# A four-layer convolution kernel on one core: layer 2 rewritten with 32-row tiles, and half of its context transfers on GpSimd's queue

## The chip, the core and the metric

The kernel runs on one core of one Trainium2 chip. Its engines are TensorE (PE, with PEld for its weight loads), VectorE (DVE), ScalarE (ACT), GpSimd (POOL) and SyncE (SP); each has its own list of instructions, and they meet through semaphores. SP, ACT and POOL can issue DMA transfers. The metric is the device time of one execution in microseconds (us), the median over runs; lower is better.

## The reference

The input `x` is 16 images of 32 x 32 points with 32 channels. Four layers run in turn, each as `x = x + layer(_gn(x))`, where `_gn` with 32 groups normalises each channel of each image. Layer 0 is a linear attention, layer 1 a deformable convolution, layer 3 a gated recurrence over a Fourier-domain kernel. The change is in layer 2, a focal modulation:

```python
y = jnp.einsum('bhwc,cd->bhwd', x, Wf) + bf
q, ctx, gates = y[..., :C], y[..., C:2 * C], y[..., 2 * C:]
ctx_all = jnp.zeros_like(ctx)
for l, k in enumerate((k0, k1, k2)):             # 3x3, 5x5, 7x7, one filter a channel
    ctx = gelu(dwconv_same(ctx, k))
    ctx_all = ctx_all + ctx * gates[..., l:l + 1]
ctx_global = gelu(jnp.mean(ctx, axis=(1, 2), keepdims=True))
ctx_all = ctx_all + ctx_global * gates[..., 3:]
x_out = q * (jnp.einsum('bhwc,cd->bhwd', ctx_all, Wh) + bh)
mu, var = mean and variance of x_out over the channels
x_out = (x_out - mu) * jax.lax.rsqrt(var + 1e-3) * gamma + beta
return jnp.einsum('bhwc,cd->bhwd', x_out, Wp) + bp
```

## The kernel before

All data is float32 and stays in SBUF. `x` is held as [128, 4, 1024]: four quadrants of 32 partitions (one image of a group of four each, its 32 channels on the partitions), four groups `g`, 1024 points. Each layer is a block in which every engine's program is written out by hand, and a block ends when all engines have reached its end. Engines run their lists in order, so what is written first is done first.

Layer 1 (from line 470) ends with the sum of its last convolution rows (L749), added to `x` by DVE (L915). `layer2` calls two blocks.

`layer2_context` (from L979) takes the statistics of `x` on DVE (L32, L35) and their root on POOL (L1041, L1043), normalises (`xn`, L1158) and projects on PE: `q` (L1068, copied to `qv` by ACT, L1119) and, with the 32 points of an image row as stationary matrix, the context and the gates (L1074), which come out with the image column `w` on the partitions. PE also makes the two Fourier fields of layer 3 there (L1059, copied by ACT, L1108). A convolution over `w` is then a product with a banded 32 x 32 matrix, one for each channel and row offset. Before, four channels stand on the 128 partitions at once, so the matrix `tz` is 128 x 128 with four 32 x 32 blocks on its diagonal. It is built on the chip: POOL zeroes it (L1044), 32 DMAs load the bands (L1025), and POOL, ACT and DVE copy them onto the diagonal (L1036). 8 channel groups x 3, 5 or 7 row offsets give 120 matmuls of 128 x 128 by up to 512 columns (L1095; each float32 matmul is two records in the trace). After each group ACT applies the gelu (L1140), DVE multiplies by the gate (L1210), adds into `acc` (L1215) and for the third filter sums over rows (L1217). The mean's gelu times its gate is added last (L1223, L1226). `keep_warm` (L43) is PE work without a result, at the end of a block.

`layer2_modulate` (from L1229) turns `acc` back to channels on the partitions: 32 transposes (L1288), ACT copies to `acct` (L1348), and 16 DMAs from SBUF to SBUF into `accq` (`to_channels`, L1267), 8 issued by SP, 8 by ACT. Then, for 8 units of 512 columns: `wh` (L1303), times `q` (DVE, L1387), centring (L1310), square (ACT, L1357), variance (L1315); root and reciprocal (L1361, L1393, on 16 partitions), spreading back (L1324, L1373), the last projection (L1329), and the sum into `x` (L1404, L1407). Layer 3 starts when the moves of `x` (SP, L1431) have landed.

## Time and profile before

| | us |
|---|---|
| median of 3 runs (lowest, highest) | 872.71 (872.16, 875.23) |
| the profiled execution, its own time | 875.76 |
| span of its trace | 873.8 |
| PE busy, share of the span | 696.0 (80%) |
| DVE busy | 587.6 (67%) |
| ACT busy | 384.7 (44%) |
| POOL busy | 273.9 (31%) |
| layer 2, from the last sum of layer 1 (475.0) to its own last sum (721.0) | 246.0 |

The profiled execution took 3.05 us more than the median; 1.96 us of it lie outside the span. A sum made on the trace is carried to the median with the factor 872.71 / 875.76. Busy shares are means over stages with different limits, so the reading goes by stretches: which engine is busy throughout in a stretch, and what each wait there ended on.

### The profile page before, as it was taken

How to read it: one execution, taken by the hardware profiler on the slowest of the kernel's cores; microseconds unless marked ns; L12 is line 12 of the kernel's file. 1: busy time of each engine (PE TensorE's matmuls, PEld its weight loads, DVE VectorE, ACT ScalarE, POOL GpSimd, SP SyncE). 2: the span in 40 equal slices, each digit the busy share in tenths (PEclk: the TensorE clock that was granted, in tenths of full speed). 3: DMA queues.
4: the chain of work that ended last, by engine and by line, in shares of the span. 5: the costliest groups of instructions: out<-in, count | busy, mean ns of one | idle time of the engine just before them, and what ended most of it. 6: DMA issues, size and time to landing. Idle time of an engine off the chain costs nothing. (4 is left out here: it accounts for less than half of the span.)

```text
span 873.8 us, 18355 instructions
## 1 busy us (share of the span) xinstructions
PE 696.0 (80%) x8078; PEld 306.2 (35%) x8078; DVE 587.6 (67%) x507; ACT 384.7 (44%) x407; POOL 273.9 (31%) x151
## 2 busy tenths in 40 slices
...
GB/s 161 1 2 3 3 2 4 140 257 194 218 216 208 221 224 218 222 224 213 204 207 57 44 39 62 1 0 1 0 0 96 1 84 109 0 0 0 54 43 96
DMA packets 42570, 83.68 MB, mean 96 GB/s; under 512 B 23035, under 2 KB 26582, under 8 KB 42143
## 3 DMA queue, kind: packets, MB, share of 16 engines
...
q10 hardware_dynamic: 384, 1.05, 0.6%
q8 instruction: 58, 0.95, 0.5%
...
## 5 line engine op out<-in xcount | busy, mean ns | idle before, releaser
L654 POOL TENSOR_SCALAR l_ramp<-l_ramp 128x1024 f32<-128x1024 f32 x64 | 178.9, 2799 | 65.4 <-ACT l_ramp L811 65.4
L908 DVE SCALAR_TENSOR_TENSOR l_prod<-l_ramp,psum 128x2048 f32<-128x2048 f32 x64 | 146.3, 2286 | 26.4 <-PE psum L738 14.7
L1095 PE MATMUL psum<-l2a_context,l2a_tz 128*128 128x496 f32 (+3 forms) x240 | 101.5, 586 | 15.2 <-DVE l2a_tz L1036 15.2
L738 PE MATMUL psum<-l_ramp,l_xs 32*32 32x512 f32 x2048 | 76.4, 619 | 31.3 <-DVE l_prod L908 25.9
L824 ACT ACTIVATE l_ramp<-l_ramp,l_shift 128x1536 f32<-128x1536 f32 x64 | 100.3, 1568 | 0.0
L900 DVE TENSOR_SCALAR l_ramp<-psum 128x1024 f32<-128x1024 f32 x64 | 78.0, 1218 | 8.5 <-PE psum L709 8.5
L811 ACT ACTIVATE l_ramp<-psum 128x1024 f32<-128x1024 f32 x64 | 65.5, 1024 | 37.8 <-PE psum L717 37.8
L1095 PEld LDWEIGHTS psum<-l2a_context,l2a_tz 128*128 128x128 f32 x240 | 46.3, 193 | 69.8 <-issue 54.4
L749 PE MATMUL psum<-l_prod,l_rsum 128*32 128x512 f32 x512 | 67.7, 605 | 1.5 <-DVE l_prod L908 1.5
L1517 POOL MEMSET l_half_one<- 128x1 f32 x1 | 0.1, 100 | 186.1 <-POOLq L975 186.1
L1140 ACT ACTIVATE l2a_context<-psum 128x512 f32<-128x512 f32 x24 | 14.3, 597 | 83.9 <-PE psum L1095 83.9
L689 PE MATMUL psum<-l_prod,l_wc 32*32 32x512 f32 x1152 | 42.5, 640 | 8.4 <-DVE l_prod L874 8.2
L1537 PE MATMUL psum<-l_xn,l_wg 128*128 128x512 f32 x96 | 43.9, 621 | 5.5 <-DVE l_xn L1667 5.5
L709 PE MATMUL psum<-l_c,l_sel 121*128 121x512 bf16 x128 | 38.5, 383 | 12.2 <-ACT l_ramp L811 12.2
L132 POOL TENSOR_TENSOR l_qs<-l_qs,l_qrec 128x2048 f32<-128x2048 f32 x8 | 29.0, 3642 | 59.7 <-DVE l_qrec L384 59.7
L818 ACT ACTIVATE l_ramp<-psum 128x512 f32<-128x512 f32 x64 | 38.2, 597 | 19.5 <-PE psum L725 19.1
L159 PE MATMUL psum<-l_w,l_xn 32*128 32x128 f32 x512 | 25.1, 349 | 23.4 <-DVE l_qs L373 16.5
L1210 DVE TENSOR_TENSOR l2a_xn<-l2a_context,l2a_gates 128x512 f32<-128x512 f32 x16 | 11.1, 692 | 48.2 <-ACT l2a_context L1140 48.2
L717 PE MATMUL psum<-l_c,l_sel 121*128 121x512 bf16 x128 | 40.4, 399 | 1.0 <-DVE l_ramp L900 1.0
L43 PE MATMUL psum<-c_ident 128*128 128x128 f32 x240 | 34.2, 310 | 7.5 <-DMA c_blocks<-in_const_blocks_dram 3.5
L738 PEld LDWEIGHTS psum<-l_ramp,l_xs 32*32 32x32 f32 x2048 | 17.6, 104 | 60.6 <-issue 58.0
L43 PEld LDWEIGHTS psum<-c_ident 128*128 128x128 f32 x240 | 33.1, 224 | 11.1 <-issue 11.1
...
## 6 DMA issues: line engine op xcount, KB each, us to landing
l_ramp<-l_rows SPq DMA_DIRECT2D x256, 192.0 KB, 4.3
...
```

The lines of the kernel that those rows point to most:

```text
L43: pe.matmul(bank[:, 0:P], const["ident"][:], const["ident"][:], start=True, stop=True)
L654: nc.gpsimd.tensor_scalar(both, both, 1.0, None, ALU.min).then_inc(s["clipped_singles"], 1)
L689: mm = pe.matmul(psum[C * n:C * n + C, q, :], wc[C * q:C * q + C, tap, parity, :], image[:, 16 * half + dy:16 * half + dy + 16, dx:dx + W] ...
L717: mm = pe.matmul(pair_ps[:, j, :], sel1[:, Q * sel + 2 + j, :], coordinate(n, 1), start=True, stop=True)
L738: mm = pe.matmul(sums_ps[C * j:C * j + C, i, :], xs[C * i:C * i + C, g % 2, q, Q * sel + j, :], ramp1[C * i:C * i + C, n % (AHEAD + 1), j, ...
L749: mm = pe.matmul(out_ps[C * q:C * q + C, :], rsum[:, Q * sel + i, :], prod[:, turn % 2, q, i, :], start=first, stop=last)
L811: act.activation(ramp1[:, n % (AHEAD + 1), 2:4, :], pair_ps, ACT.Relu).then_inc(s["half_clipped"], 1)
L824: act.activation(rows, rows, ACT.Relu, bias=shift0[:, 0:1]).then_inc(s["shifted0"], 1)
L900: dve.tensor_scalar(ramp1[:, n % (AHEAD + 1), 0:2, :], pair_ps, 0.0, 1.0, ALU.max, ALU.min)\
L908: dve.scalar_tensor_tensor(prod[:, n // Q % 2, n % Q].rearrange("p i n -> p (i n)"), ramp0[:, n % RING, :], 1.0, sums_ps.rearrange("p i n ...
L1095: mm = pe.matmul(out[:, :, lo:hi], tz[:, cg, ROWS[l] + reach + d, :, :], context[:, l % 2, cg, :, lo + d:hi + d], start=(d == 0), stop=(d ...
L1537: mm = pe.matmul(psum[:, n % 8, :], wg[:, gate, part, to, :], xn[:, part, f, columns(half)], start=(part == 0), stop=(part == 1))
```

## The change

Layer 2 is written anew; layers 0 and 3 keep their code.

- The statistics of `x` for layer 2 and their root move into layer 1's end, and three of its tables are loaded in layer 0.
- `tz` is gone. The bands (`band0` to `band2`) come ready from the host in three DMAs. A convolution matmul is 32 x 32 by up to 512 columns, and 16 of them (4 row quadrants `a` by 4 column quadrants `j`) make one row offset of 16 channels. Two halves of 16 channels are worked on in turn; ACT and DVE take a half (128 x 2048) at a time.
- Where the second filter's result lies turned by quadrant, its product with the gate goes through 16 DMAs from `turned` to `moved` before it is added. The last product of the second half is POOL's.
- The projections run without a loop, and the Fourier fields come after the first of them.
- In `layer2_modulate` half of the 16 transfers are issued by POOL instead of ACT, `modulate` and `centre` use one PSUM bank each, variance, root and reciprocal are laid out on 128 partitions, and the spread back is done for four units at a time.

```diff
+            for g in (G - 1, G):
+                pool.wait_ge(s["stats_after"], g)
+                part = slice(0, G - 1) if g < G else slice(G - 1, G)
+                nc.gpsimd.tensor_scalar(const["rstd"][:, part], const["mv"][:, part, 1], EPS_GN, None, ALU.add)\
+                  .then_inc(s["after_eps"], 1)
+                pool.wait_ge(s["after_eps"], g - G + 2)
+                nc.gpsimd.tensor_tensor(const["rstd"][:, part], const["rstd"][:, part], const["neg_half"][:, part], ALU.pow)
...
+            dve.wait_ge(s["added"], NH * (G - 1))
+            for g in range(G - 1):
+                group_stats(nc, dve, x, g, after[:, g], const["mv"], s["seen_after"], g + 1, s["stats_after"])
+            dve.wait_ge(s["added"], NH * G - 1)
+            nc.vector.bn_stats(after[:, G - 1, 0, :], x[:, G - 1, 0:BANK]).then_inc(s["seen_after"], 1)
             add(TOTAL // (SETS * Q) - 1)
...
+            dve.wait_ge(s["added"], NH * G)
+            nc.vector.bn_stats(after[:, G - 1, 1, :], x[:, G - 1, BANK:N]).then_inc(s["seen_after"], 1)
+            dve.wait_ge(s["seen_after"], G + 1)
+            nc.vector.bn_aggr(const["mv"][:, G - 1, :], after[:, G - 1, :, :]).then_inc(s["stats_after"], 1)
...
-    band = acc[:].rearrange("p b c h -> p (b c h)")[:, 0:CG * TAPS * W].rearrange("p (t w) -> p t w", w=W)
-    tz = sb("tz", [P, CG, TAPS, Q, W])
...
+    bands = [sb(f"band{l}", [P, CG, size, W]) for l, size in enumerate(SIZES)]
+    xn = sb("xn", [P, G, N])
+    even = sb("even", [P, B, CG, H])
+    odd = sb("odd", [P, B, CG, H])
...
+    moved = sb("moved", [P, CG, BH])
+    dft = moved[0:49 * 2, 0:4].rearrange("p c n -> p (c n)").rearrange("p (k n) -> p k n", k=2)
...
-            sp.dma_start(band[col:P:W], w["kpad"][:, :, W - 1 - col:2 * W - 1 - col]).then_inc(s["band_loaded"], 16)
+        for l in range(FOCAL):
+            sp.dma_start(bands[l][:], w[f"band{l}"]).then_inc(band_loaded[l], 16)
...
+        sp.wait_ge(s["gated_done"], 2 * HALVES)
+        sp.wait_ge(s["ab_done"], 8)
+        for r in range(Q):
+            for k in range(Q):
+                sp.dma_start(moved[quadrant(k), r:CG:Q, :], turned[quadrant(r), k:CG:Q, :]).then_inc(s["product_moved"], 16)
...
+        def project(g):
...
+                mm = pe.matmul(psum[:, half, :], wq[:], xn[:, g, half * BANK:(half + 1) * BANK], start=True, stop=True)
...
+        def convolve(l, half):
+
+            source, reach = (even, odd)[l % 2], SIZES[l] // 2
+            if l > 0:
+                pe.wait_ge(s["gelu_done"], HALVES * (l - 1) + half + 1)
+            rows = sorted(range(-reach, reach + 1), key=abs)
+            for d in rows:
+                lo, hi = max(0, -d), min(H, H - d)
+                for j in range(Q):
+                    for a in range(Q):
+                        slot = Q * half + j
+                        out = psum[quadrant(j), Q * half + a, :].rearrange("p (b h) -> p b h", h=H)
+                        mm = pe.matmul(out[:, :, lo:hi], bands[l][quadrant(a), slot, reach + d, :],
+                                       source[quadrant(a), :, slot, lo + d:hi + d], start=(d == 0), stop=(d == rows[-1]))
+            mm.then_inc(s["conv_done"], 1)
+
+        pe.wait_ge(const["later_loaded"], const["later_count"])
+        project(0)
...
+        for g in range(1, G):
+            project(g)
...
+            pe.wait_ge(band_loaded[l], 16)
+            for half in range(HALVES):
+                convolve(l, half)
+                if l == FOCAL - 1:
+                    pe.wait_ge(s["hsum_done"], half + 1)
+                    pe.matmul(psum[:, Q * half, 0:Q * B], const["blocks"][:],
+                              hsum[:, half].rearrange("p b c -> p (b c)"),
+                              start=True, stop=True).then_inc(s["total_done"], 1)
+        keep_warm(pe, psum[:, 1, :], const, 6)
...
+        copy_q(0)
...
+        for l in range(FOCAL - 1):
+            for half in range(HALVES):
+                gelu(l, half)
+        act.wait_ge(s["a_scaled"], 2)
+        for part in range(2):
+            act.activation(mag[:, part, :], ab[:, 0, part, :], ACT.Square).then_inc(s["mag_step"], 1)
+        for half in range(HALVES):
+            gelu(FOCAL - 1, half)
+            gelu_mean(half)
+
+    @block.gpsimd
+    def _(pool):
+        pool.wait_ge(s["global_done"], 2)
+        pool.wait_ge(s["product_moved"], 16 * Q * Q)
+        nc.gpsimd.tensor_tensor(spare, gate(FOCAL), ctx_g[:, 1].unsqueeze(3).broadcast_to([P, B, Q, H]),
+                                ALU.mult).then_inc(s["gated3_done"], 1)
 
...
+            dve.tensor_scalar(xn[:, g, :], x[:, g, :], const["mv"][:, g, 0:1], const["rstd"][:, g:g + 1],
+                              ALU.subtract, ALU.mult).then_inc(s["xn_ready"], 1)
+        dve.wait_ge(const["later_loaded"], const["later_count"])
+        take_context(0)
+        take_context(1)
...
+        take_context(2)
+        take_context(3)
+
+        first_product(0)
+        dve.wait_ge(s["mag_step"], 4)
+        dve.tensor_scalar(mag[:, 0, :], mag[:, 2, :], EPS_MAG, None, ALU.add).then_inc(s["scale_step"], 1)
+        dve.wait_ge(s["scale_step"], 2)
+        dve.reciprocal(mag[:, 1, :], mag[:, 0, :]).then_inc(s["scale_step"], 1)
+        first_product(1)
+        second_product(0)
+        dve.wait_ge(s["scale_step"], 3)
+        dve.scalar_tensor_tensor(mag[:, 0, :], mag[:, 3, :], 0.95, mag[:, 1, :], ALU.mult, ALU.mult)\
+           .then_inc(s["scale_step"], 1)
+        second_product(1)
+        dve.wait_ge(s["ab_copied"], 4)
+        dve.wait_ge(s["scale_step"], 4)
+        for part in range(2):
+            dve.tensor_tensor(ab[:, 0, part, :], ab[:, 0, part, :], mag[:, 0, :], ALU.mult).then_inc(s["a_scaled"], 1)
+        dve.wait_ge(s["mag_step"], 6)
+        dve.tensor_tensor(a2[:], mag[:, 0, :], mag[:, 1, :], ALU.add).then_inc(s["a2_done"], 1)
+
+        sum_rows(0)
+        third_product(0)
+        add(0, gated[:], lambda: dve.wait_ge(s["gated_done"], 5))
+        for half in range(HALVES):
+            add(half, gathered(moved, half), lambda: dve.wait_ge(s["product_moved"], 16 * Q * Q))
         dve.wait_ge(s["global_done"], 1)
-        for cg in range(CG):
-            dve.wait_ge(s["added"], CG * (FOCAL - 1))
-            if cg >= 2:
-                dve.wait_ge(s["added3"], cg - 1)
-            dve.tensor_tensor(gated[:, cg % 2], ctx_g[:, cg, :].unsqueeze(2).broadcast_to([P, B, H]), gates[:, FOCAL],
-                              ALU.mult).then_inc(s["gated3_done"], 1)
-            dve.wait_ge(s["gated3_done"], cg + 1)
-            dve.tensor_tensor(acc[:, :, cg], acc[:, :, cg], gated[:, cg % 2], ALU.add).then_inc(s["added3"], 1)
-
-
-def layer2_modulate(nc, ctx, psum, x, const, acc, qv, tables, early, CG):
+        dve.wait_ge(s["added"], count[0])
+        dve.tensor_tensor(gated[:], gate(FOCAL), ctx_g[:, 0].unsqueeze(3).broadcast_to([P, B, Q, H]),
+                          ALU.mult).then_inc(s["a2_done"], 1)
+        dve.wait_ge(s["a2_done"], 2)
+        dve.tensor_tensor(four(acc, 0), four(acc, 0), gated[:], ALU.add).then_inc(s["added3"], 1)
+        sum_rows(1)
+        third_product(1)
+        add(1, gated[:], lambda: dve.wait_ge(s["gated_done"], 6))
+        add(1, spare, lambda: dve.wait_ge(s["gated3_done"], 1))
...
+    def to_channels(queue, g, quadrants, signal):
 
         queue.wait_ge(s["copied"], H // HB)
         for r in quadrants:
             queue.dma_start(accq[r:P:Q, g, :], acct[C * g:C * g + C, r].rearrange("p h w -> p (h w)"))\
-                 .then_inc(arrived[g], 16)
-
-    def late(n):
-
-        return DEEP + (n + DEEP // 2) % DEEP
+                 .then_inc(signal[g], 16)
...
+    @block.gpsimd
+    def _(pool):
+        for g in range(G):
+            to_channels(pool, g, (2, 3), brought)
...
-        keep_warm(pe, psum[:, 6, :], const, 2)
+        keep_warm(pe, psum[:, 6, :], const, 4)
...
+            if u >= 1:
+                pe.wait_ge(s["xo_done"], u)
+            pe.wait_ge(arrived[g], 16 * 2)
+            pe.wait_ge(brought[g], 16 * 2)
+            pe.matmul(psum[:, MOD, :], wh[:], accq[:, g, BANK * half:BANK * half + BANK], start=True, stop=True)\
               .then_inc(s["mod_done"], 1)
...
-              .then_inc(s["var_done"], 1)
+            for k in range(Q):
+                mm = pe.matmul(psum[C * k:C * k + C, VAR + half, 0:QUART], avg[:, g, :],
+                               sq[:, u % 2, QUART * k:QUART * (k + 1)], start=(g == 0), stop=(g == G - 1))
+            mm.then_inc(s["var_done"], 1)
...
+            pe.matmul(psum[:, OUT + n % G, :], w2[:], xo[:, n, :], start=True, stop=True).then_inc(s["out_done"], 1)
+
+        for u in range(UNITS + 2):
+            if u < UNITS:
+                modulate(u)
+            if 1 <= u <= UNITS:
+                centre(u - 1)
+            if u >= 2:
+                variance(u - 2)
+            if u == G + 3:
+                invert(0)
+        for n in range(G):
             project(n)
-        pe.wait_ge(s["scaled"], UNITS)
-        keep_warm(pe, psum[:, 4, :], const, 4)
+        invert(1)
+        for n in range(G, UNITS):
+            project(n)
+        pe.wait_ge(s["inv_copied"], 2)
+        keep_warm(pe, psum[:, 3, :], const, 4)
...
-        for g in range(G):
-            to_channels(act, g, (2, 3))
...
                 root(0)
+            if u == UNITS - 2:
+                copy_inverse(0)
...
+        copy_inverse(1)
```

Three places of the instruction lists, before and after. On PE, the end of the projections and the first convolution (`l2a_tz` the blocks on the diagonal, `l2_wcg` and `l2a_wcg` the projection's weights, `even` and `odd` the context):

```order
L1062 COMPARE_AND_BRANCH
L1095 MATMUL psum<-l2a_context,l2a_tz 128x512 [waits l2a_q_read,l2a_gates_ready,l2a_ab_copied,l2a_ctx0_ready,l2a_tz_set]
L1095 MATMUL psum<-l2a_context,l2a_tz 128x16x31 x2
L1095 MATMUL psum<-l2a_context,l2a_tz 128x512
L1095 MATMUL psum<-l2a_context,l2a_tz 128x16x31 x2
```

```order
L1094 MATMUL psum<-l2a_even,l2a_band0 32x512 [waits l2a_ab_copied,l2a_q_read,l2a_band_loaded0,l2a_ctx0_ready,l2a_ctx0_read]
L1094 MATMUL psum<-l2a_even,l2a_band0 32x512 x15
L1094 MATMUL psum<-l2a_even,l2a_band0 32x16x31 x32
L1094 MATMUL psum<-l2a_even,l2a_band0 32x512 x16
L1094 MATMUL psum<-l2a_even,l2a_band0 32x16x31 x32
L1094 MATMUL psum<-l2a_odd,l2a_band1 32x512 [waits l2a_gelu_done,l2a_band_loaded1]
```

The wait on the copied blocks (`tz_set`) is gone, and a group of three matmuls has become two groups of 48 small ones. On DVE, the end of the context's sum (`l2a_xn` before holds a product; after it is the POOL product's place):

```order
L1210 TENSOR_TENSOR l2a_xn<-l2a_context,l2a_gates 128x512 [waits l2a_added,l2a_gelu_done]
L1215 TENSOR_TENSOR l_acc<-l_acc,l2a_xn 128x16x32 [waits l2a_added,l2a_gated_done]
L1217 TENSOR_REDUCE l2a_hsum<-l2a_context 128x16
L1223 TENSOR_TENSOR l2a_xn<-l2a_ctx_g,l2a_gates 128x512 [waits l2a_added,l2a_global_done]
L1226 TENSOR_TENSOR l_acc<-l_acc,l2a_xn 128x16x32 [waits l2a_gated3_done]
```

```order
L1223 TENSOR_REDUCE l2a_hsum<-l2a_odd 128x64 [waits l2a_gelu_done]
L1218 TENSOR_TENSOR l2a_gated<-l2a_odd,l2a_gates 128x2048 [waits l2a_gelu_done]
L1231 TENSOR_TENSOR l_acc<-l_acc,l2a_gated 128x16x128 [waits l2a_added,l2a_gated_done]
L1231 TENSOR_TENSOR l_acc<-l_acc,l2a_moved 128x16x128 [waits l2a_added,l2a_product_moved] x2
L1270 TENSOR_TENSOR l2a_gated<-l2a_gates,l2a_ctx_g 128x2048 [waits l2a_added,l2a_global_done]
L1273 TENSOR_TENSOR l_acc<-l_acc,l2a_gated 128x16x128 [waits l2a_a2_done]
L1223 TENSOR_REDUCE l2a_hsum<-l2a_odd 128x64 [waits l2a_gelu_done]
L1218 TENSOR_TENSOR l2a_gated<-l2a_odd,l2a_gates 128x2048 [waits l2a_added3,l2a_gelu_done]
L1231 TENSOR_TENSOR l_acc<-l_acc,l2a_gated 128x16x128 [waits l2a_added,l2a_gated_done]
L1231 TENSOR_TENSOR l_acc<-l_acc,l2a_xn 128x16x128 [waits l2a_added,l2a_gated3_done]
```

The second half's sum over rows (the seventh row) now stands behind two sums that wait for the 16 transfers (`product_moved`). On POOL, from the root of the statistics on:

```order
L1041 TENSOR_SCALAR l2a_rstd<-l2a_mv 128x4 [waits l2a_stats_done]
L1043 TENSOR_TENSOR l2a_rstd<-l2a_rstd,neg_half 128x4 [waits l2a_var_eps]
L1044 MEMSET l2a_tz 128x15360
L1036 COPY l2a_tz<-l_acc 32x120x32 [waits l2a_band_loaded,l2a_tz_zeroed]
L973 UNCONDITIONAL_BRANCH
```

```order
L1171 UNCONDITIONAL_BRANCH [waits barrier_Pool_Activation_PE_DVE_SP_gather]
L1175 TENSOR_TENSOR l2a_xn<-l2a_gates,l2a_ctx_g 128x2048 [waits l2a_product_moved,l2a_global_done]
L994 UNCONDITIONAL_BRANCH
L1332 UNCONDITIONAL_BRANCH [waits barrier_Pool_Activation_PE_DVE_SP_gather]
L1320 DMA l2b_accq<-l2b_acct 32x1024 [waits l2b_copied]
L1320 DMA l2b_accq<-l2b_acct 32x1024
```

The memset and the copy are gone, and one product and eight DMA issues (the last two rows four times) have come.

## Rows read from the trace of the kernel before

**Rows 1.** Stretches: from:to, length, each engine's busy us, granted TensorE clock, DMA share, GB/s.

```profile
450.00:475.00 25.00, 19.40 (x257) 4.35 (x249) 17.52 (x11) 13.92 (x14) 11.05 (x4) 1.00 0.34 81
567.00:603.00 36.00, 36.00 (x89) 16.59 (x88) 15.17 (x22) 6.67 (x10) 0.00 (x0) 1.00 0.00 0
```

**Rows 2.** DVE in order of time: start, length, line, [idle before, what ended it].

```profile
206.84 2.29 DVE L889 TENSOR_TENSOR l_rest<-l_prod,l_split 128x2048 f32<-128x2048 f32 x1 [8.83 <-ACT l_split L801]
...
474.35 0.69 DVE L915 TENSOR_TENSOR x<-psum,x 128x512 f32<-128x512 f32 x1 [3.76 <-PE psum L749]
475.45 1.29 DVE L32 BATCH_NORM_STATS2 l2a_stats<-x 128x6 f32<-128x512 f32 x2 [0.41 <-PEq L478]
...
483.08 13.65 DVE L1158 TENSOR_SCALAR l2a_xn<-x,l2a_mv,l2a_rstd 128x1024 f32 x2 [1.92 <-POOL l2a_rstd L1043]
...
556.57 0.69 DVE L1187 TENSOR_SCALAR l_xr<-l_xr 128x1024 f32<-128x1024 f32 x1
557.29 6.55 DVE L1189 RECIPROCAL l_xr<-l_xr 128x1024 f32<-128x1024 f32 x1
...
720.25 0.75 DVE L1407 SCALAR_TENSOR_TENSOR x<-l2b_out,l2b_shift,x 128x512 f32<-128x512 f32 x1
```

**Rows 3.** POOL in order of time, two stretches.

```profile
207.82 3.95 POOL L654 TENSOR_SCALAR l_ramp<-l_ramp 128x1024 f32<-128x1024 f32 x1 [4.32 <-ACT l_ramp L811]
...
482.57 12.89 POOL L1044 MEMSET l2a_tz<- 128x15360 f32 x1
```

**Rows 4.** PE in order of time, from the Fourier fields to the end of layer 2.

```profile
481.92 9.00 PE L1059 MATMUL psum<-l2a_context,l_kern 98*128 98x512 f32 x16 [4.11 <-DMA l_kern<-in_L_conv_kern_dram]
...
496.15 3.70 PE L1068 MATMUL psum<-l2a_xn,l2a_wq 128*128 128x512 f32 x4 [5.23 <-DVE l2a_xn L1158]
...
504.90 1.98 PE L1068 MATMUL psum<-l2a_xn,l2a_wq 128*128 128x512 f32 x4 [0.30 <-PE psum L1074]
...
510.65 1.13 PE L1074 MATMUL psum<-l2a_wcg,l2a_xn 128*32 128x48 f32 x83 [1.67 <-issue]
...
524.23 3.05 PE L1074 MATMUL psum<-l2a_wcg,l2a_xn 128*32 128x48 f32 x256
542.52 19.92 PE L1095 MATMUL psum<-l2a_context,l2a_tz 128*128 128x512 f32 x41 [15.24 <-DVE l2a_tz L1036]
...
658.94 3.84 PE L1288 MATMUL psum<-c_ident,l_acc 128*128 128x128 f32 x32 [1.31 <-PEq L973]
...
668.85 1.10 PE L1303 MATMUL psum<-l2b_accq,l_wh 128*128 128x512 f32 x2 [2.63 <-DMA l2b_accq<-l2b_acct]
...
679.04 1.12 PE L1303 MATMUL psum<-l2b_accq,l_wh 128*128 128x512 f32 x2
...
681.91 1.13 PE L1303 MATMUL psum<-l2b_accq,l_wh 128*128 128x512 f32 x2
...
720.34 5.99 PE L43 MATMUL psum<-c_ident 128*128 128x128 f32 x32 [0.91 <-DVE l2b_out L1404]
```

**Rows 5.** The page's costliest groups: count | busy, mean ns of one | idle before.

```profile
L1095 PE MATMUL psum<-l2a_context,l2a_tz 128*128 128x496 f32 (+3 forms) x240 | 101.5, 586 | 15.2 <-DVE l2a_tz L1036 15.2
L738 PE MATMUL psum<-l_ramp,l_xs 32*32 32x512 f32 x2048 | 76.4, 619 | 31.3 <-DVE l_prod L908 25.9
L654 POOL TENSOR_SCALAR l_ramp<-l_ramp 128x1024 f32<-128x1024 f32 x64 | 178.9, 2799 | 65.4 <-ACT l_ramp L811 65.4
```

**Rows 6.** Groups of instructions with shapes kept apart: ACT and POOL.

```profile
L310 ACT ACTIVATE l_ke<-psum 128x2048 f32<-128x2048 f32 x8 | 15.0, 1879 | 8.2 <-PE psum L200 8.2
L132 POOL TENSOR_TENSOR l_qs<-l_qs,l_qrec 128x2048 f32<-128x2048 f32 x8 | 29.0, 3642 | 59.7 <-DVE l_qrec L384 59.7
```

**Rows 7.** DMA issues by line: ns min/median/max of one issue, first and last start.

```profile
L1267 ACTq DMA_DIRECT2D l2b_accq<-l2b_acct x8: 567/1020/1862, 663.7 to 671.2; - x8
L1431 SPq DMA_DIRECT2D l_xr<-x x16: 464/548/598, 700.1 to 721.5; - x16
L634 POOL DMA_DIRECT2D l_images<-l_ramp x16: 550/552/1134, 159.4 to 184.0; - x16
```

More of the change, by code:

```diff
@@ L984, in layer2_context @@
     HB = 8
+    NJ = H // HB
+    HALVES = 2
+    BH = B * H
     def sb(name, shape, dt=F32):
@@ L1011, in layer2_context, with quadrant, gate @@
              "global_done gated3_done added3 ab_done ab_copied mag_step scale_step a_scaled a2_done")
     s = {n: sem(n) for n in names.split()}
-    xn_ready, projected = ([sem(f"{n}{a}") for a in range(2)] for n in ("xn_ready", "projected"))
+    band_loaded = [sem(f"band_loaded{l}") for l in range(FOCAL)]
     block = ctx.enter_context(nc.Block())
-    LOADS = 3
+    def quadrant(r):
+        return slice(C * r, C * r + C)
+    def gate(l):
+        return gates[:, l].unsqueeze(2).broadcast_to([P, B, Q, H])
@@ new lines, in take_context @@
+        def take_context(g):
+            for j in range(NJ):
+                dve.wait_ge(s["ctx0_done"], NJ * g + j + 1)
+                rows = psum[:, 2 + j, 0:HB * COLS].rearrange("p (h k) -> p h k", k=COLS)
+                part = rows[:, :, 0:CG * Q].rearrange("p h (q c) -> p c q h", q=Q)
+                bias = bctx.unsqueeze(2).unsqueeze(3).broadcast_to([P, CG, Q, HB])
+                out = even[:, Q * g:Q * g + Q, :, HB * j:HB * j + HB].rearrange("p q c h -> p c q h")
+                dve.tensor_tensor(out, part, bias, ALU.add)\
+                   .then_inc(s["ctx0_ready"], 1)
+                part = rows[:, :, CG * Q:COLS].rearrange("p h (q l) -> p l q h", q=Q)
+                bias = bgate.unsqueeze(2).unsqueeze(3).broadcast_to([P, GATES, Q, HB])
+                dve.tensor_tensor(gates[:, :, Q * g:Q * g + Q, HB * j:HB * j + HB], part, bias, ALU.add)\
+                   .then_inc(s["ctx0_read"], 1)
@@ new lines, in third_product, with sum_rows, add @@
+        def third_product(half):
+            dve.wait_ge(s["gelu_done"], 2 * HALVES + half + 1)
+            if half > 0:
+                dve.wait_ge(s["added3"], 1)
+            dve.tensor_tensor(gated[:], four(odd, half), gate(2), ALU.mult).then_inc(s["gated_done"], 1)
+        def sum_rows(half):
+            dve.wait_ge(s["gelu_done"], 2 * HALVES + half + 1)
+            dve.tensor_reduce(hsum[:, half], four(odd, half), AX.X, ALU.add).then_inc(s["hsum_done"], 1)
+        count = [0]
+        def add(half, source, wait):
+            wait()
+            dve.wait_ge(s["added"], count[0])
+            dve.tensor_tensor(four(acc, half), four(acc, half), source, ALU.add).then_inc(s["added"], 1)
+            count[0] += 1
@@ L1258, in layer2_modulate @@
     arrived = [sem(f"arrived{g}") for g in range(G)]
+    brought = [sem(f"brought{g}") for g in range(G)]
     block = ctx.enter_context(nc.Block())
@@ new lines, in variance, with invert @@
+            mm.then_inc(s["var_done"], 1)
+        def invert(half):
+            bank = OUT if half == 0 else 0
+            pe.wait_ge(s["rstd_done"], half + 1)
+            for g in range(G):
+                for k in range(Q):
+                    mm = pe.matmul(psum[:, bank + k, QUART * g:QUART * (g + 1)], spread[C * k:C * k + C, g, :],
+                                   rstd[C * k:C * k + C, half, :], start=True, stop=True)
+            mm.then_inc(s["inv_done"], 1)
+        def project(n):
+            if n == 0:
+                pe.wait_ge(s["inv_copied"], 1)
+            if n >= G:
+                pe.wait_ge(s["scaled"], n - G + 1)
+            pe.matmul(psum[:, OUT + n % G, :], w2[:], xo[:, n, :], start=True, stop=True).then_inc(s["out_done"], 1)
```

368 lines of the change are left out of this document (124 added, 244 removed).

## The prediction

> **What bounds the kernel now.** I read the page's shares first, and they mislead: PE at 80% and DVE at 67% are means. So I went by time through layer 2, first the busy time of stretches, then each engine in order of time, and at each wait what ended it.
>
> From 475.0 to 721.0 three limits take turns. Up to 542.5 it is preparation. DVE normalises two groups in 13.65 us, where a step of the same form and size took 0.69 [rows 2], because POOL's memset runs from 482.57 for 12.89 [rows 3] and both end together near 495.5. PE gets its first projection at 496.15 and then stands 15.24 us for the copied blocks until 542.52 [rows 4]. From there to 658.9 PE is the limit: 36.00 busy in a stretch of 36.00, clock 1.00 [rows 1], 101.5 us of convolution in all [rows 5]. In modulate the first transfers gate PE until 668.85, then three matmuls a unit run back to back, 2.87 from 679.04 to 681.91 [rows 4]. At the end PE's warming work from 720.34 to 726.3 holds the block's end, 5.3 behind DVE's last sum of 721.0 [rows 2, 4].
>
> The sum is made on the profiled execution (875.76) and carried to the median by 872.71 / 875.76.
>
> **Start of the projections: -16.2.** Layer 2's statistics move into layer 1's end. Three groups of them (1.29 and an aggregation, 1.4 each, 4.2 together) go where DVE idles 3.76 before the last sum at 474.35 [rows 2]; the last group's halves (0.65 each), its sum (0.69) and aggregation end near 476.6. The root on POOL cost DVE 1.92, so 478.5; then a block start 0.41 and one normalisation of 0.7 [rows 2], now with no memset beside it. PE starts at 479.9 instead of 496.15. The three table loads in layer 0 stand on a queue that is not waited for there: nothing, or 1 us.
>
> **Projections to first convolution: 46.4 becomes 37.3, -9.1.** The first group has a cold q (3.70 against 1.98 warm [rows 4]) and 4.8 of small matmuls, 8.5 together. A small-matmul group took 3.05 at 524.23, but 4.8 where the code ran for the first time and PE stood 1.67 with no wait to see [rows 4]. Straight-line code is new each time, so I take 4.8 for all four, and 1.98 + 4.8 + 0.1 = 6.88 for each of the last three, 20.6. The eight field matmuls took 9.00 from a cold start; the cold pair's excess was 1.72 [rows 4], so 7.2 here. DVE's last read adds 1.0. The 15.24 of waiting goes. The bands (2 MB in three transfers, issued at the block's start) have 37 us to arrive. Bounds: 7 us less without the gaps, 8 more if PE stays cold.
>
> **First convolution to the transposes: 116.4 becomes 59.3, -57.1.** The nearest row for 16 small matmuls side by side is layer 1's: 2048 records, 32 to a step, are 64 steps in 76.4 us [rows 5], 1.19 a step, at a granted clock of 1.00 [rows 1]. There are 2 x (3 + 5 + 7) = 30 steps, 36 us. That is less than DVE's chain, which becomes the limit. Its pieces are 2.29 for a 128 x 2048 product [rows 2] and 1.88 for ACT's gelu of that size [rows 6]. From 517.2: three steps and a gelu to 522.9; then first product 2.29, a small step 0.69, the reciprocal 6.55 [rows 2], first product of the other half, second product, a scaling step of 1.2, second product: 540.7. Layer 3's two scalings, ACT's squares and their sum take 6.6, to 547.3, while the third filter's first half is ready at about the same time. Row sum, product, add (3 x 2.29): 554.2.
>
> Then the adds of the 16 moved pieces. SP may issue from 540.8; at 0.55 an issue [rows 7] the last goes at 549.6, and as the first transfers of modulate were issued at 663.7 and let PE go at 668.85 [rows 4, 7], 5.1 with the issue, I take 3.9 after the issue: 553.5, hidden by 0.7. If each issue takes 1.02, as ACT's did when two queues issued at once [rows 7], and the landing is 4.7 behind it, they are there at 561.8, 7.6 late. Two adds to 558.8, the mean's product and add to 563.4, then row sum 565.7 (only now: it stands behind those adds).
>
> The spare product takes POOL 3.64 [rows 6], beside DVE's third product and its add. The nearest row says that they do not overlap: POOL's ramp step took 3.95 where the mean is 2.80 [rows 3, 5], and it began at 207.82, inside DVE's product of two operands in SBUF from 206.84 to 209.13 [rows 2]; 209.13 + 2.80 is near its end. So third product, POOL's product and DVE's add follow each other in one order or another, and the last add ends at 565.7 + 2.29 + 3.64 + 2.29 + 2.29 = 576.2, the block at 576.5. Without the lock it ends at 573.2, and PE's own warming work (48 records, partly cold) would end last, at 574.6. So the lock costs 1.6, and I take it. The Trainium skill (SBUF — State Buffer, section "SBUF: two separate sides") calls this an exclusive lock on a port pair that GpSimd and a VectorE operation with two SBUF inputs share, held for the whole instruction; the two rows above agree.
>
> Bounds of this part: 1.6 less without the lock; 7.6 more if the transfers are late; 9 to 15 more if PE runs cold.
>
> **Transposes to first product: 9.9 stays.** SP's pair still gates the first group. A POOL issue takes 552 ns against 1020 on ACT [rows 7], but ACT has nothing else to do then, so the change of queue itself is worth between -1 and +2 us; I take nothing. The Trainium skill (DMA: Bandwidth & Descriptors, section "Issuing engine by pattern") speaks against it: plain transfers belong on the sync queue, and those of GpSimd are generally slower; by its first-byte times (about 1 us against 0.6) an estimate is +0.4 here, and no row yet shows it.
>
> **First product to the last sum: 52.2 becomes 39.9, -12.3.** The fourth product starts 9.5 after the first (10.2 now [rows 4]). Then variance is four small matmuls at once, about 0.3 for 0.96, so a unit takes 2.25 for 2.87: five units 11.2. With the first spread (1.6) and the last units, variance ends 25.2 after the start. Then the first projection 1.0, two units of DVE (0.69 + 0.75 [rows 2], 1.44 each) 2.9, the second reciprocal 0.9 (6.55 for 1024 columns, 128 now), spread 1.6, ACT's copy 1.9, four units 5.8, handshakes 0.6: 39.9. Bounds: 3 us either way; if the clock falls in the last units, where each matmul pair would take as much longer as the cold q does [rows 4], 4 more.
>
> **Last sum to layer 3: 5.7 (5.3 and a block start of 0.4) becomes 3.9, -1.8.** The warming work now starts earlier, behind the last copy, so the moves of `x` decide: two issues of 0.55 [rows 7] and a landing, which on 64 partitions instead of 32, with no other transfer about, I take at 2.8.
>
> Sum: -16.2 - 9.1 - 57.1 + 0 - 12.3 - 1.8 = -96.5. 875.76 - 96.5 = 779.3, times 0.9965 is **776.5**.
>
> **The rivals.** (a) The moved transfers come late and stand on DVE's chain: +7.6, 784. For: issues of 1.02 when queues are shared; against: here SP issues alone, like the 548 ns of the moves [rows 7]. (b) The clock stays at 1.2 GHz through the projections and the first filter, as DVE's chain leaves PE idle in between: +15 to +25, 791 to 801. For: the q matmuls after a wait took 3.70 for 1.98 [rows 4]; against: layer 1's steps of this shape ran at 1.00 with PE busy 19.40 of 25.00 [rows 1]. (c) No first-time gaps and quicker transfers: -8, 768.5. (d) Slower than before: the 16 small matmuls do not run side by side. A step may take 1.19 + 96.5 / 30 = 4.4 us before the whole gain is gone. One after the other they take 16 x 0.85 (a matmul of two records near 0.43) = 13.6 a step, +374, near 1150; four at a time give 3.8 a step and +79, 855, still faster. Against: layer 1 has the very shape, partitions and count, at 1.19. (e) The queue change doesn't do what it says: POOL's transfers arrive later than ACT's did, since descriptors are made late, and every group's first product waits for them: +7, 783. Against: POOL's 16 issues at 159.4 to 184.0 took 552 ns as a rule, once 1134 [rows 7].
>
> **How the numbers follow.** Forecast 0.70, (a) 0.10, (b) 0.09, (c) 0.06, (d) one after the other 0.02, (e) 0.03. The range 765 to 797 holds the forecast with its bounds, (a), (c), (e) and half of (b). About 0.5% is what a measurement of this kernel can tell from no change; only (d) ends slower, and for no change several misses of 95 us in all would have to meet: 0.97, 0.01, 0.02.
>
> **What the profile after would show.** First projection on PE near 480, with no DVE row of 13 us. A first convolution near 517 that waited for DVE, not for a band. A step of 16 at 1.15 to 1.19; PE with idle time that ends on ACT's gelu, and DVE with almost none from 523 to 576. DVE's add of `moved` without an idle time that ends on a DMA, else (a). POOL's product near 4 us or its neighbours on DVE longer than 2.29: the lock. Granted clock under 0.8 between 480 and 545: (b). Modulate's first product 10 us behind the first transpose, and waits there that end on SP's transfers rather than POOL's, else (e). Units 2.25 apart. Wrong altogether would be a DVE product of this form at well over 2.29, since twelve of them stand in line: each 0.3 us is worth 4 us.

## The result, and the profile after

The changed kernel takes **786.0 us** (median of 4 runs, 783.12 to 786.64) against 872.94 before: a ratio of 0.8994, 95% interval 0.8965 to 0.9022. The forecast was 776.5, within 765 to 797. The profiled execution took 786.56, span 784.8.

Layer 2, cut at the places that the forecast used: from layer 1's last sum into `x` (P0, 473.0) to PE's first projection (P1), first convolution (P2), first transpose (P3), modulate's first product (P4), the last sum (P5) and layer 3's first statistics (P6), all in us:

| | P0-P1 | P1-P2 | P2-P3 | P3-P4 | P4-P5 | P5-P6 | layer 2 |
|---|---|---|---|---|---|---|---|
| before | 21.1 | 46.4 | 116.4 | 9.9 | 52.2 | 5.6 | 251.6 |
| forecast | 4.9 | 37.3 | 59.3 | 9.9 | 39.9 | 3.9 | 155.2 |
| after | 6.2 | 43.5 | 58.5 | 11.9 | 39.5 | 4.7 | 164.3 |

Of the 89.0 us between the spans 87.2 are layer 2's. Layers 0 and 1 ended 2.1 earlier, though the place varies from 470.1 to 475.0 over the traces of this study, so layer 2's own length is what the runs are compared by.

PE after, in order of time (columns as in [rows 4], which it answers):

```profile
479.19 3.75 PE L1070 MATMUL psum<-l2a_xn,l_wq 128*128 128x512 f32 x4 [7.91 <-DVE l2a_xn L1235]
482.87 2.41 PE L1077 MATMUL psum<-l_wcg,l2a_xn 128*32 128x48 f32 x207
489.48 1.07 PE L1077 MATMUL psum<-l_wcg,l2a_xn 128*32 128x48 f32 x49 [4.20 <-issue]
490.48 8.66 PE L1105 MATMUL psum<-l2a_moved,l_kern 98*128 98x512 f32 x16
498.98 1.88 PE L1070 MATMUL psum<-l2a_xn,l_wq 128*128 128x512 f32 x4
...
512.55 1.01 PE L1077 MATMUL psum<-l_wcg,l2a_xn 128*32 128x48 f32 x74 [2.16 <-issue]
513.49 3.68 PE L1070 MATMUL psum<-l2a_xn,l_wq 128*128 128x512 f32 x4
...
520.92 1.05 PE L1077 MATMUL psum<-l_wcg,l2a_xn 128*32 128x48 f32 x78 [1.67 <-issue]
522.70 6.89 PE L1094 MATMUL psum<-l2a_even,l2a_band 32*32 32x512 f32 x188 [0.73 <-DVE l2a_gates L1192]
...
571.16 7.41 PE L43 MATMUL psum<-c_ident 128*128 128x128 f32 x48
581.18 5.42 PE L1341 MATMUL psum<-c_ident,l_acc 128*128 128x128 f32 x32 [2.61 <-PEq L994]
...
593.03 1.10 PE L1357 MATMUL psum<-l2b_accq,l_wh 128*128 128x512 f32 x2 [1.38 <-DMA l2b_accq<-l2b_acct]
```

The 15.24 us ahead of the first convolution are gone, but the projections now stand still with no wait to see ("issue"): 4.20, 1.98, 0.22, 2.16 and 1.67 us, 10.2 in all, of which three are shown. The fourth group's q ran cold (3.68, at a granted clock of 0.53, near the lower level of 1.2 GHz), and so in part did the transposes: 5.42 at a granted clock of 0.69, for the 3.84 of [rows 4]. DVE after, in the same columns, answers [rows 2]:

```profile
472.29 0.67 DVE L922 TENSOR_TENSOR x<-psum,x 128x512 f32<-128x512 f32 x1
...
478.23 2.98 DVE L1235 TENSOR_SCALAR l2a_xn<-x,mv,rstd 128x1024 f32<-128x1024 f32 x4 [4.30 <-PEq L477]
...
528.84 2.29 DVE L1205 TENSOR_TENSOR l_acc<-l2a_odd,l2a_gates 128x2048 f32<-128x2048 f32 x1 [6.20 <-ACT l2a_odd L1138]
...
559.02 4.69 DVE L1231 TENSOR_TENSOR l_acc<-l_acc,l2a_moved 128x2048 f32<-128x2048 f32 x2
...
570.54 2.28 DVE L1218 TENSOR_TENSOR l2a_gated<-l2a_odd,l2a_gates 128x2048 f32<-128x2048 f32 x1
572.86 5.61 DVE L1231 TENSOR_TENSOR l_acc<-l_acc,l2a_gated 128x2048 f32<-128x2048 f32 x1
578.57 2.29 DVE L1231 TENSOR_TENSOR l_acc<-l_acc,l2a_xn 128x2048 f32<-128x2048 f32 x1
...
637.31 1.29 DVE L32 BATCH_NORM_STATS2 l_stats<-l_xr 128x6 f32<-128x512 f32 x2 [4.73 <-DMA l_xr<-x]
```

From 528.84 to the block's end DVE hardly waits (2.07 and 0.54 us, both for ACT); its add of `moved` has no idle time ahead of it. At the block's start it waits 4.30. Which engine that hangs on is seen in POOL's rows and in its end of layer 1's block:

```profile
474.33 0.58 POOL L663 TENSOR_TENSOR rstd<-rstd,neg_half 128x1 f32<-128x1 f32 x1
571.71 4.61 POOL L1175 TENSOR_TENSOR l2a_xn<-l2a_gates,l2a_ctx_g 128x2048 f32<-128x2048 f32 x1 [96.79 <-ACTq L994]
```

```profile
L477 POOLq DRAIN x1: 3645/3645/3645, 474.3 to 474.3; - x1
```

POOL's root ends at 474.91, and its drain, the last thing before the engines meet, at 477.94. The view of waits names PE's sequencer, which had been done long before.

### The profile page after: what moved, and what is told of

Its sections match the earlier page's. It is cut to its first block and busy times, and to the rows that moved or that the text cites. A ratio compares the mean times of both kernels' runs of the same rounds, so it can differ in the third digit from the quotient of the medians.

```text
span 784.8 us, 19690 instructions
## 1 busy us (share of the span) xinstructions
PE 603.5 (77%) x8864; PEld 273.9 (35%) x8864; DVE 557.6 (71%) x456; ACT 376.4 (48%) x379; POOL 265.7 (34%) x160
## 5 line engine op out<-in xcount | busy, mean ns | idle before, releaser
L1605 PE MATMUL psum<-l_xn,l_wg 128*128 128x512 f32 x96 | 44.4, 626 | 8.4 <-DVE l_xn L1735 8.4
L132 POOL TENSOR_TENSOR l_qs<-l_qs,l_qrec 128x2048 f32<-128x2048 f32 x8 | 29.0, 3640 | 59.4 <-DVE l_qrec L384 59.4
L1175 POOL TENSOR_TENSOR l2a_xn<-l2a_gates,l2a_ctx_g 128x2048 f32<-128x2048 f32 x1 | 4.6, 4612 | 96.8 <-ACTq L994 96.8
L43 PE MATMUL psum<-c_ident 128*128 128x128 f32 x208 | 29.0, 306 | 6.9 <-DMA c_blocks<-in_const_blocks_dram 3.4
L43 PEld LDWEIGHTS psum<-c_ident 128*128 128x128 f32 x208 | 28.1, 220 | 8.5 <-issue 8.5
L1605 PEld LDWEIGHTS psum<-l_xn,l_wg 128*128 128x128 f32 x96 | 19.3, 202 | 32.9 <-issue 32.9
L696 PEld LDWEIGHTS psum<-l_prod,l_wc 32*32 32x32 f32 x1152 | 21.4, 106 | 25.2 <-issue 18.8
L159 PEld LDWEIGHTS psum<-l_w,l_xn 32*128 32x128 f32 x512 | 20.4, 234 | 26.4 <-DVE l_qs L373 17.8
L287 ACT ACTIVATE l_qs<-l_qs 128x2048 f32<-128x2048 f32 x8 | 15.3, 1910 | 27.6 <-DVE l_qs L373 27.6
```

Of the source, the lines that this page charges most:

```text
L43: pe.matmul(bank[:, 0:P], const["ident"][:], const["ident"][:], start=True, stop=True)
L159: mm = pe.matmul(psum[:, bank + q, j * P:(j + 1) * P], xn[quadrant(q), g % 2, n * P:(n + 1) * P], weight(q), start=(j == 0), stop=(j == 3 ...
L696: mm = pe.matmul(psum[C * n:C * n + C, q, :], wc[C * q:C * q + C, tap, parity, :], image[:, 16 * half + dy:16 * half + dy + 16, dx:dx + W] ...
L1605: mm = pe.matmul(psum[:, n % 8, :], wg[:, gate, part, to, :], xn[:, part, f, columns(half)], start=(part == 0), stop=(part == 1))
```

## The experiments

In every run of the changed kernel P4-P5 and P5-P6 stayed between 37.7 and 40.2 and between 4.2 and 4.9; the others, and the whole:

| run | P0-P1 | P1-P2 | P2-P3 | P3-P4 | layer 2 | median | ratio to before (95%) |
|---|---|---|---|---|---|---|---|
| again | 6.2 | 42.7 | 60.2 | 11.9 | 165.0 | 784.65 | 0.8975 (0.8938 to 0.9011) |
| a_act | 6.2 | 44.9 | 59.0 | 9.8 | 162.3 | 782.67 | 0.8960 (0.8921 to 0.8998) |
| c_root | 3.7 | 42.9 | 59.2 | 10.5 | 160.1 | 781.09 | 0.8950 (0.8912 to 0.8988) |
| d_loop | 6.3 | 40.0 | 58.0 | 11.8 | 158.8 | 781.33 | 0.8936 (0.8902 to 0.8970) |
| b_dve | 6.2 | 42.4 | 57.0 | 10.4 | 161.1 | 782.51 | 0.8968 (0.8922 to 0.9013) |
| e_warm8 | 6.2 | 44.0 | 59.3 | 10.4 | 164.3 | 783.96 | 0.8953 (0.8906 to 0.9000) |
| h_five | 6.2 | 44.1 | 59.5 | 10.4 | 164.1 | 785.26 | 0.8989 (0.8937 to 0.9040) |
| g_poolload | 6.2 | 43.3 | 57.9 | 11.2 | 162.0 | 783.61 | one run |
| k_scale | 6.2 | 44.4 | 59.4 | 10.5 | 164.6 | 785.10 | 0.8947 (0.8908 to 0.8985) |
| i_best | 3.7 | 39.4 | 56.8 | 10.5 | 153.9 | 772.01 | 0.8843 (0.8801 to 0.8885) |
| j_best2 | 3.7 | 38.8 | 55.1 | 10.3 | 150.2 | 772.72 | 0.8829 (0.8792 to 0.8865) |

The single edits' intervals overlap with that of `again`, so none of them is shown to be faster or slower as a whole; what each did is read from its rows, which are those of one execution each.

**The changed kernel once more** (`again`).

> The changed kernel itself, as the measure for the others on the same chip. 783 to 787 us, the first projection on PE 3 us later than layer 1's tail explains, five stretches on PE in the projections in which it waits for nothing that is seen (10 us in all), and DVE's chain as in the first profile.

It repeats itself: P0-P1 6.24 for 6.23, five unseen waits in the projections again, 4.46 the longest.

**The queue alone** (`a_act`; ACT's copies are done when it issues):

```diff
-    @block.gpsimd
-        for g in range(G):
-            to_channels(pool, g, (2, 3), brought)
     @block.scalar
+        for g in range(G):
+            to_channels(act, g, (2, 3), brought)
```

> ScalarE issues the eight transfers instead of GpSimd. Theory: the change of queue is worth next to nothing, since all sixteen transfers share the same way and SP's own issues already stretch to 1.7 to 1.9 us; the first product stays 10 to 12 us behind the first transpose and the fourth product 9.5 to 11 behind the first; the median within 2 us of the changed kernel. Rival 1: GpSimd's late descriptors are what made this stretch 1.95 us longer than forecast; then it falls back to 9.9 and the median by 2 us. Rival 2: GpSimd's cheap issue (0.53 us) helps; then ScalarE's queue makes the groups come 3 us apart and costs 2 to 4 us.

Issues after, then with ACT (ns of one, as in [rows 7]):

```profile
L1320 SPq DMA_DIRECT2D l2b_accq<-l2b_acct x8: 542/1162/1919, 587.3 to 596.5; - x8
L1320 POOL DMA_DIRECT2D l2b_accq<-l2b_acct x8: 526/526/682, 587.6 to 591.5; - x8
```

```profile
L1320 SPq DMA_DIRECT2D l2b_accq<-l2b_acct x8: 542/1044/1567, 585.1 to 592.4; - x8
L1320 ACTq DMA_DIRECT2D l2b_accq<-l2b_acct x8: 574/1034/1562, 585.1 to 592.5; - x8
...
590.15 1.10 PE L1352 MATMUL psum<-l2b_accq,l_wh 128*128 128x512 f32 x2 [0.74 <-DMA l2b_accq<-l2b_acct]
```

POOL issues in half the time, but SP's eight issues then take longer: from the first to the last start they take 9.1 to 9.5 us in the eleven traces with POOL's queue, 7.3 here and in the kernel before. From SP's first issue to the first product it is 5.7 us (587.3 to 593.03) with POOL, 5.0 (585.1 to 590.15) with ACT: the queue in the title costs 0.6 to 0.7 here, and medians 2 us apart can't tell it from nothing. Most of the 2.1 that P3-P4 fell by are transposes that ran at the full clock in this execution (3.82). The seven traces with POOL's queue in which they did so too have 10.3 to 10.5 there, against 9.8: again 0.5 to 0.7. By the Trainium skill (DMA: Bandwidth & Descriptors, section "Issuing engine by pattern", and the first-byte times of its section "Specifications") the estimate was +0.4; the rows agree in sign, and are a little larger.

**The root of the statistics** (`c_root`), moved from layer 1's end to the first thing in the context block:

```diff
-            for g in (G - 1, G):            # end of layer 1, POOL
-                ... rstd of three groups, then of the last
+        nc.gpsimd.tensor_scalar(const["rstd"][:], const["mv"][:, :, 1], EPS_GN, None, ALU.add)
+        nc.gpsimd.tensor_tensor(const["rstd"][:], const["rstd"][:], const["neg_half"][:, 0:G], ALU.pow)
```

> The root of layer 2's statistics moves from the end of layer 1's block to the start of the next, still on GpSimd. Theory: GpSimd, as the last worker of layer 1, makes its drain at the block's end (3 us beyond its last instruction) stand on the path; then DVE's wait at the block's start falls from 4.3 to under 2.5 us with the root in it, and the kernel is 2 to 3 us faster (783). Rival: the root itself takes that long; then DVE waits as long for the root and nothing changes (within 0.7 us).

```profile
473.10 2.98 DVE L1234 TENSOR_SCALAR l2a_xn<-x,mv,rstd 128x1024 f32<-128x1024 f32 x4 [1.73 <-POOL rstd L1169]
```

```profile
L477 POOLq DRAIN x1: 5845/5845/5845, 456.6 to 456.6; - x1
```

DVE's wait is 1.73 with the whole root in it, P0-P1 falls by 2.6. The drain still lasts 3 us beyond POOL's last operation, which ends at 459.40, but now ends at 462.4, where nobody waits. The root is not slow; the place where POOL is last is.

**What lengthens that drain** was asked by giving POOL one of SP's early loads in the context block (`g_poolload`):

```diff
     @block.gpsimd
+        pool.dma_start(tables["wh"][:], w["Wh"]).then_inc(s["pool_loaded"], 16)
+        pool.wait_ge(s["pool_loaded"], 16)
```

> GpSimd loads one table (wh, 64 KB) at the start of the context block, where SyncE did, and waits for it. Theory: a block in which GpSimd has issued a transfer ends with a drain on GpSimd 3 us beyond its last instruction; then its drain here ends near 579.5 instead of 0.1 us behind its product, still ahead of VectorE's last add, and the time stays within 2 us. Rival: the 3 us belong to the end of layer 1 alone; then the drain ends with the product, as in the changed kernel.

```profile
L994 POOLq DRAIN x1: 4742/4742/4742, 570.9 to 570.9; - x1
```

It ends at 575.65, 0.2 us behind POOL's product of 570.94 to 575.48, so one early transfer from POOL in a block is not enough to bring it about. Layer 1's many (the 16 issues of [rows 7] among them) were not tried, and what adds 3 us at its end, in both kernels, stays open. This trace also lacks the queue's price: from SP's first issue to the first product it takes 5.1 us (586.5 to 591.56), where the ten others with POOL's queue take 5.6 to 5.8. It is one trace, and why is open too.

**The projections in a loop** (`d_loop`) of two passes, two groups and four field matmuls a pass. To fit it, `xn` holds two groups instead of four, and DVE's and ACT's steps are put in another order:

```diff
-        project(0) ... eight field matmuls ... project(1), project(2), project(3)
+        with pe.Fori(0, G // 2) as i:
+            project(i, 0)
+            ... four field matmuls, dft[:, bass.ds(i, 1), ...] ...
+            project(i, 1)
```

> The projections in two passes of a loop over a body of two groups with four of the field matmuls, instead of straight-line code. Theory: PE's unseen waits are the first reading of code; the second pass has none, the last two groups take 5 to 5.5 us each instead of 7.6 and 8.5, and the kernel is 4 to 6 us faster (780 to 782). Rival: the waits are for something else (the reads of PSUM by DVE, the clock); then the second pass shows them too and the time stays within 1.5 us.

PE's second pass, and below it the instruction queue's packets from 470 to 523 (packets, MB, share), first of the changed kernel, then of this one:

```profile
504.52 3.67 PE L1071 MATMUL psum<-l2a_xn,l_wq 128*128 128x512 f32 x4 [0.36 <-issue]
508.12 2.93 PE L1077 MATMUL psum<-l_wcg,l2a_xn 128*32 128x48 f32 x256
510.98 3.79 PE L1105 MATMUL psum<-l2a_moved,l_kern 98*128 x8
514.60 1.88 PE L1071 MATMUL psum<-l2a_xn,l_wq 128*128 128x512 f32 x4
516.41 2.93 PE L1077 MATMUL psum<-l_wcg,l2a_xn 128*32 128x48 f32 x256
```

```profile
q8 instruction: 8, 0.13, 1.1%
```

```profile
q8 instruction: 4, 0.07, 0.5%
```

The second pass shows only 0.36 of unseen wait, its small matmuls take 2.93 a group, and half as many packets of code are fetched; P1-P2 is 2.7 to 3.5 below the changed kernel's two traces. So the unseen waits are PE waiting for code that it reads for the first time. The Trainium skill (Runtime: NRT & Kernel Launch, section "Instruction fetch mechanics") has the sequencer stream code ahead in blocks of 256 instructions, at a cost that is mostly hidden, and names the stall behind a taken branch as one reason to prefer unrolling. Here the measurement decides against it: with matmuls of 48 columns straight-line code stood 10.2 us, and the loop 6.9 (4.32 and 2.21 in its first pass, 0.36 in its second).

The longest of these waits, 4.1 to 4.6 us in all twelve traces of the new layer, is always the first. In each it falls where the block's own loads keep the DMA engines busy (DMA share 0.92 to 1.07 during the wait), while the later waits of the first profile fall where the share is 0.00. That the fetch of code waits behind these loads is a reading only; no run moved them.

**The product on DVE** (`b_dve`):

```diff
-        nc.gpsimd.tensor_tensor(spare, gate(FOCAL), ...)
+        dve.tensor_tensor(spare, gate(FOCAL), ...)     # ahead of the add of spare
```

> The mean's product of the second half on VectorE instead of GpSimd. Theory: the two engines shut each other out, so GpSimd's 4.61 us stand inside VectorE's add of 5.61; with the product on VectorE (2.29) and the add back at 2.29 the stretch from the third product's start to the last add's end falls from 10.3 to about 9.2 us, and the shorter pause of PE may keep the clock for the transposes (3.84 instead of 5.42 us): 1 to 3 us faster than the changed kernel. Rival: they do not shut each other out and the add is long for another reason; then VectorE has 2.3 us more to do and the kernel is 1 to 2 us slower.

```profile
569.46 2.28 DVE L1211 TENSOR_TENSOR l2a_gated<-l2a_odd,l2a_gates 128x2048 f32<-128x2048 f32 x1
571.78 2.29 DVE L1224 TENSOR_TENSOR l_acc<-l_acc,l2a_gated 128x2048 f32<-128x2048 f32 x1
573.99 2.28 DVE L1271 TENSOR_TENSOR l2a_xn<-l2a_gates,l2a_ctx_g 128x2048 f32<-128x2048 f32 x1
576.30 2.29 DVE L1224 TENSOR_TENSOR l_acc<-l_acc,l2a_xn 128x2048 f32<-128x2048 f32 x1
```

The four end 9.1 us after the first began (10.3 after the change), with one operation more on DVE. The add that took 5.61 beside POOL takes 2.29. In the first profile POOL's product ended at 576.32, 3.50 behind the third product on DVE, and the add ended 2.15 behind POOL: the three follow each other as under a lock that one engine holds at a time. PE's pause shrank to 0.63 and its transposes took 3.84.

**A third more warming work** (`e_warm8`; `keep_warm(..., 6)` becomes 8):

> PE's warming work at the end of the context block is longer by a third (8 rounds of four matmuls instead of 6). Theory: the pause of 2.6 us between its end and the transposes is what lets the clock fall; with some 0.8 us of pause left the transposes take 3.84 us instead of 5.42 and the kernel is 1.5 us faster. Rival: the clock falls for another reason, the transposes stay at 5.4 us and the time stays, or PE becomes the last of the block and it is 0.5 us slower.

PE's work after the last product of the convolution:

```profile
570.77 9.86 PE L43 MATMUL psum<-c_ident 128*128 128x128 f32 x64
580.93 3.84 PE L1341 MATMUL psum<-c_ident,l_acc 128*128 128x128 f32 x32 [0.30 <-PEq L994]
```

P3-P4 falls from 11.9 to 10.4. Over the twelve traces of the new layer the 32 transposes took 3.8 us behind pauses of 0.30 to 1.96 (eight) and 5.4 behind 2.44 to 2.80 (four). Of the eight with POOL's product and the old warming work four ran warm and four cold, so the edit's own effect is the pause of 0.30, and one execution can't show more. The whole kernel's time can't show 1.5 us here.

**The kernel before without its lock** (`f_memset`):

```diff
+        pool.wait_ge(xn_ready[1], 1)
         nc.gpsimd.memset(tz[:], 0.0).then_inc(s["tz_zeroed"], 1)
```

> The kernel before, with GpSimd's memset held back until the first two groups are normalised, so that it no longer shuts VectorE out. Theory: it was one of two locks in a row; the projections start 10 to 12 us earlier (484 instead of 496), but the first convolution still waits for the loaded bands and their copies and stays at 541 to 545, so the time is that of the kernel before within 2 us. Rival, as the forecast's split into parts has it: the lock itself was worth 12 us or more; then the time falls to 858 to 862.

```profile
479.05 1.53 DVE L1159 TENSOR_SCALAR l2a_xn<-x,l2a_mv,l2a_rstd 128x1024 f32 x2 [1.92 <-POOL l2a_rstd L1043]
...
540.08 5.33 PE L1096 MATMUL psum<-l2a_context,l2a_tz 128*128 128x512 f32 x8 [23.28 <-DVE l2a_tz L1036]
```

The lock is real (1.53 for the 13.65 of [rows 2]) and was worth nothing: ratio 0.9982, 0.9948 to 1.0017. The projections start 5 us earlier, not 10 to 12, since PE was still at the fields, and PE then stands 23.28 us for the copied bands.

**Five rows of the third filter instead of seven** (`h_five`; `sorted(...)[:5]` leaves out the two outermost rows):

> The changed kernel without the two outermost rows of the third filter (left out: 4 of the 30 steps of 16 matmuls, 4.8 us of PE). Theory: VectorE's chain sets the length of this stretch, PE has 5 to 8 us of waiting in it; the time stays within 1 us of the changed kernel. Rival: PE's convolution still sets the end; then it is 2.4 to 4.8 us faster.

785.26 and 59.5 for P2-P3: nothing was won with 4 of PE's 30 steps gone. The test is weaker than it was meant to be, as PE's busy time in the stretch fell by 1.6 us instead of 4.8 (39.47 for 41.06), at a granted clock of 0.80 for 0.88. But the gelu behind the last of these steps is done 4.2 us before DVE reads it (2.7 in the first profile): PE's convolution does not set the stretch's end, DVE's chain does.

**The scalings moved** (`k_scale`) to modulate's start:

```diff
-        dve.reciprocal(mag[:, 1, :], mag[:, 0, :])    # and five more, context
+        dve.reciprocal(mag[:, 1, :], mag[:, 0, :])    # behind wpg, modulate
```

> Layer 3's scalings (the reciprocal of 6.55 us and five more operations, 12 us of VectorE) leave the context's chain for the start of modulate, where VectorE waits for transposes and transfers. Theory: VectorE's chain sets the context's length, but behind it stand the third filter's first half on PE (ready 3.5 us before it is used) and the 16 moved transfers (0.6 us before); so 2 to 3.5 us of the 12 are won, modulate stays as it is within 1 us, and the kernel is 2 to 3 us faster. Rivals: all 12 us are won, or modulate grows by as much as the context shrinks and nothing changes.

```profile
549.86 2.29 DVE L1220 TENSOR_REDUCE l2a_hsum<-l2a_odd 128x64 f32<-128x2048 f32 x1 [4.15 <-ACT l2a_odd L1138]
...
560.43 4.69 DVE L1228 TENSOR_TENSOR l_acc<-l_acc,l2a_moved 128x2048 f32<-128x2048 f32 x2 [3.76 <-DMA l2a_moved<-l2a_xn]
```

Nothing was won: the 12 us that left the chain came back as waits, 14.4 us in place of 2.6. Of these 10.6 are for ACT's gelus, 4.15 the longest, ahead of which ACT waits for PE's convolution; 3.76 are for the moved transfers. So PE's convolution stands close behind DVE's chain, and the cover that the transfers had was DVE's own work.

**Together**, first three edits (`i_best`), then the scalings too (`j_best2`):

> Three edits together: the root of the statistics at the start of the context block, the projections in two passes of a loop, and the mean's product of the second half on VectorE. Each alone shortened layer 2 by 2.6 to 6 us. Theory: they lie one behind the other on the path, so the sums add: layer 2 in 155 to 158 us instead of 164 to 165, median 775 to 778. Rival: what one saves the next wait takes; then 779 to 782.

> The three edits and the moved scalings together. Theory: 2 to 3 us below the run with three edits, 773 to 776. Rival: the moved transfers now gate VectorE fully and the fourth edit gives nothing on top.

Root, loop and product on DVE give 153.9 us of layer 2, 11 below `again`, and 772.01 us: 0.8843 against 0.8975, intervals apart. That beats both kernels. The scalings on top shorten the trace's layer 2 by 3.7, but the medians (772.72) show no difference.

## Why the prediction was right or wrong

- **Start of the projections, -16.2; measured -14.9.** The statistics fit into layer 1's tail about as worked out; they push the last sum itself back by 0.9 (it starts 4.70 behind DVE's last product, 3.76 before), which the cut at P0 leaves out of the 14.9. Missed: POOL is the last worker there, and its drain stands 3 us on the path; without it P0-P1 is 3.7. And the reason given for the gain, the lock, was not worth it alone: bands that come ready let the projections' early start count.
- **Projections, -9.1; measured -2.9. This is the step that failed, a term of the right kind mis-sized:** PE's waits for new code. I took 1.67 for each of four groups, 6.7; they came to 10.2, 4.20 of it in the first group. The fields took 8.5 for 7.2, and a second q ran cold, 1.7 (in `again` it did not, and the unseen waits were 10.8). Together 6.5. The prediction had only the waits of the loop before to go by, 1.55 and 1.67, and these stood beside a DMA share of 0.35.
- **Convolution and DVE's chain, -57.1; measured -57.9.** DVE's chain was the limit, by its rows and `h_five`, with PE's convolution close behind it (`k_scale`). The moved transfers had landed when DVE came (rival (a) did not happen, though `k_scale` brought it about). From the third product to the last add it took 10.3 for the 10.5 worked out with the lock, and 9.1 in `b_dve` without it. Rivals (b) and (d) did not happen either: the granted clock from 480 to 545 was 0.93, and the first filter's six steps took about 1.15 each, at a clock of 1.00.
- **Transposes to first product, 0; measured +1.9.** 1.6 of it is the cold clock behind a pause of 2.61 on PE, which the lock lengthens (0.63 without it, in `b_dve`), a step that I had not followed; with the lock and the same warming work it ran cold in four traces of eight, so whether it is paid varies between executions. The rest, 0.4, is of the size that the change of queue costs.
- **Modulate, -12.3; measured -12.6.** The units stood 2.27 apart.
- **Last sum to layer 3, -1.8; measured -0.9.** The landings on `xr` took 3.7 at the median; before they took 2.9, and I had 2.8.

These come to 9.3 us less than forecast; layers 0, 1 and 3 and what lies outside the span gave back 2.0, and 2.2 come from carrying the sum to the median: the profiled execution after is only 0.6 above its median. That makes the 9.5 between 776.5 and 786.0.
